# A state-space block: taps of TensorE for two quarters of the convolution, another order on ScalarE, and a quarter of the scan's drive on GpSimd

## The edit

In the first stage the last quarter, too, is convolved by TensorE with the tap weights, so VectorE convolves two quarters instead of three. The buffers of the series (`tiny`, `mask`) become one for each quarter. ScalarE runs the squares and logarithms of the first three quarters before it turns to the last quarter's silu, and ends with a small exponential. The product du is made by VectorE for all quarters, no longer by GpSimd for three of them. The sums of the quantized weights go to another PSUM bank, and the gates use banks 2 and 3.

In the scan the drive's last quarter of columns (128 of 512, in both halves) is made by GpSimd from an SBUF copy of the B row, which ScalarE makes two steps ahead; VectorE makes the other three quarters, and waits for that copy as well.

```diff
-        PROJ = {(1, 0): 0, (1, 1): 2, (2, 0): 0, (2, 1): 2, (3, 0): 3, (3, 1): 0}
-        CONV = (1, 3)
-        ORDER = [(1, 0), (1, 1), (2, 0), (2, 1), (3, 0), (3, 1)]
+        PROJ = {(1, 0): 0, (1, 1): 2, (2, 0): 0, (2, 1): 2}
+        CONV = {(0, 0): 1, (0, 1): 3, (3, 0): 1, (3, 1): 0}
+        ORDER = [(1, 0), (1, 1), (2, 0), (2, 1)]
...
-                def conv(h):
+                def conv(q, h):
 
                     pe.wait_ge(s_tap, h + 1)
-                    dst, src = seqs(ub[:, CONV[h], :]), seqs(w["QT"][:, quarter(0)])
+                    dst, src = seqs(ub[:, CONV[q, h], :]), seqs(w["QT"][:, quarter(q)])
                     for s in range(4):
...
-                        pe.wait_ge(s_si, 8)
                     wait(pe, s_g, n - 1)
                     m = 2 + n // Q
-                    pe.matmul(ub[:, 1 + n % 2, :], W[:, m * P:(m + 1) * P], w["QT"][:, quarter(n % Q)], start=True,
+                    pe.matmul(ub[:, 2 + n % 2, :], W[:, m * P:(m + 1) * P], w["QT"][:, quarter(n % Q)], start=True,
                               stop=True).then_inc(s_gm, 1)
 
                 pe.wait_ge(s_w, 144)
                 project(0)
-                conv(0)
+                conv(0, 0)
                 project(1)
                 project(2)
-                conv(1)
+                conv(0, 1)
+                project(3)
                 pe.wait_ge(s_one, 3)
-                pe.wait_ge(s_wsum, 3)
-                pe.matmul(zb[:, 0, 0:3], ones[:], wsum[:], start=True, stop=True).then_inc(s_wm, 1)
-                project(3)
                 x_dbl(0)
-                project(4)
-                pe.wait_ge(s_wr, 1)
                 step_sizes(0)
                 x_dbl(1)
-                project(5)
                 step_sizes(1)
+                pe.wait_ge(s_si, 4)
+                pe.wait_ge(s_wsum, 3)
+                pe.matmul(ub[:, 3, 0:3], ones[:], wsum[:], start=True, stop=True).then_inc(s_wm, 1)
                 x_dbl(2)
+                conv(3, 0)
                 step_sizes(2)
+                pe.wait_ge(s_dc, 3)
+                conv(3, 1)
                 x_dbl(3)
                 step_sizes(3)
+                pe.wait_ge(s_wr, 1)
...
                 def square(q):
 
                     act.wait_ge(s_e, q + 1)
-                    wait(act, s_sp, q - 1)
-                    act.activation(tiny[:, q % 2], neg[:, :, quarter(q)], ACT.Square, bias=third[:, 0:1],
+                    act.activation(tiny[:, q], neg[:, :, quarter(q)], ACT.Square, bias=third[:, 0:1],
                                    scale=0.5).then_inc(s_sq, 1)
 
...
-                silu(0, 0, CONV[0])
+                silu(0, 0, CONV[0, 0])
                 act.wait_ge(s_dc, 1)
                 silu(1, 0)
                 act.wait_ge(s_dc, 2)
                 silu(1, 1)
                 act.wait_ge(s_cm, 2)
-                silu(0, 1, CONV[1])
+                silu(0, 1, CONV[0, 1])
                 act.wait_ge(s_dc, 3)
                 silu(2, 0)
                 x_rows(0)
@@ -1622,33 +1614,33 @@
                 silu(2, 1)
                 z_parts(0)
                 x_rows(1)
-                act.wait_ge(s_dc, 5)
-                silu(3, 0)
                 z_parts(1)
-                act.wait_ge(s_dc, 6)
-                silu(3, 1)
                 exp(0)
+                act.wait_ge(s_one, 3)
+                square(0)
                 exp(1)
                 x_rows(2)
+                square(1)
                 act.activation(v["a"][:], v["a"][:], ACT.Exp).then_inc(s_a, 1)
-                act.wait_ge(s_one, 3)
-                square(0)
                 z_parts(2)
+                exp(2)
+                square(2)
+                log(0)
+                log(1)
+                log(2)
+                for h in range(2):
+                    act.wait_ge(s_cm, 3 + h)
+                    silu(3, h, CONV[3, h])
                 x_rows(3)
-                square(1)
-                exp(2)
                 z_parts(3)
                 exp(3)
-                log(0)
-                log(1)
-                square(2)
-                log(2)
                 square(3)
                 log(3)
                 for n in range(2 * Q):
                     act.wait_ge(s_gm, n + 1)
-                    act.activation(v["gate"][:, n // Q, quarter(n % Q)], ub[:, 1 + n % 2, :],
+                    act.activation(v["gate"][:, n // Q, quarter(n % Q)], ub[:, 2 + n % 2, :],
                                    ACT.Silu).then_inc(s_g, 1)
+                act.activation(junk[:, 0:2], cb[:], ACT.Exp)
...
-                for q in range(Q - 1):
-                    pool.wait_ge(s_sp, q + 1)
-                    pool.tensor_tensor(v["du"][:, :, quarter(q)], v["delta"][:, :, quarter(q)],
-                                       v["u"][:, :, quarter(q)], ALU.mult)
                 clear(pool, old)
...
-                    link(dve.copy_predicated(delta, mask[:, q % 2], tiny[:, q % 2]))
+                    link(dve.copy_predicated(delta, mask[:, q], tiny[:, q]))
                     dve.tensor_tensor(delta, delta, v["du"][:, :, quarter(q)], ALU.add).then_inc(s_sp, 1)
+                    dve.wait_ge(s_sp, q + 1)
+                    dve.tensor_tensor(v["du"][:, :, quarter(q)], delta, v["u"][:, :, quarter(q)], ALU.mult)
 
                 dve.wait_ge(s_w, 144)
                 for h in range(2):
@@ -1717,12 +1707,11 @@
                     last.then_inc(s_tap, 1)
                 for n in range(4):
                     conv(n)
+                    if n == 2:
+                        rows_lo(0)
+                rows_lo(1)
                 dve.wait_ge(s_wm, 1)
-                dve.tensor_scalar(wscale[:], zb[:, 0, 0:3], 1.0 / (D * FD), 1e-5, ALU.mult, ALU.max).then_inc(s_wr, 1)
-                rows_lo(0)
-                conv(4)
-                conv(5)
-                rows_lo(1)
+                dve.tensor_scalar(wscale[:], ub[:, 3, 0:3], 1.0 / (D * FD), 1e-5, ALU.mult, ALU.max).then_inc(s_wr, 1)
                 dve.wait_ge(s_wr, 1)
                 link(dve.reciprocal(wrec[:], wscale[:]))
                 for k in range(3):
@@ -1730,21 +1719,18 @@
                 link(last)
                 link(dve.tensor_scalar(raw[:], raw[:], ROUND - 1.0, ROUND + 1.0, ALU.max, ALU.min))
                 dve.tensor_scalar(wq[:], raw[:], ROUND, None, ALU.subtract)
+                series(0)
                 rows_lo(2)
-                series(0)
-                rows_lo(3)
+                series(1)
                 dve.wait_ge(s_a, 2)
                 dve.tensor_scalar(v["a"][:], v["a"][:], -1.0, None, ALU.mult)
-                series(1)
+                series(2)
                 softplus(0)
                 softplus(1)
-                series(2)
+                rows_lo(3)
                 softplus(2)
                 series(3)
                 softplus(3)
-                dve.wait_ge(s_sp, Q)
-                dve.tensor_tensor(v["du"][:, :, quarter(Q - 1)], v["delta"][:, :, quarter(Q - 1)],
-                                  v["u"][:, :, quarter(Q - 1)], ALU.mult)
...
+    DCOL = 3 * SBLK // 4
...
+                def b_rows(i):
+
+                    act.wait_ge(s_bm, i + 1)
+                    wait(act, s_dp, i - 1)
+                    act.activation(bs[:, i % 2, :], Bp[:, DCOL:], ACT.Copy).then_inc(s_b, 1)
+
+                b_rows(0)
+                b_rows(1)
                 act.wait_ge(s_z, 1)
...
                     wait(act, s_hc, i - 1)
                     act.activation(cs[:, i % 2, :], Cp[:], ACT.Copy).then_inc(s_c, 1)
+                    if i + 2 < NSTEP:
+                        b_rows(i + 2)
...
                 def drive(i):
 
                     k, n = steps[i]
-                    dve.wait_ge(s_bm, i + 1)
+                    dve.wait_ge(s_b, i + 1)
                     wait(dve, s_h, i - 1)
-                    dve.tensor_tensor(dB[:, i % 2], v["du"][:, :, block(k)], both(Bp[:]), ALU.mult).then_inc(s_db, 1)
+                    dve.tensor_tensor(dB[:, i % 2, :, 0:DCOL], v["du"][:, :, k * SBLK:k * SBLK + DCOL],
+                                      both(Bp[:, 0:DCOL]), ALU.mult).then_inc(s_db, 1)
 
                 def scan(i):
 
                     dve.wait_ge(s_da, i + 1)
                     dve.wait_ge(s_db, i + 1)
+                    dve.wait_ge(s_dp, i + 1)
                     wait(dve, s_hc, i - 1)
                     dve.tensor_tensor_scan(flat(H[:, i % 2]), flat(dA[:, i % 2]), flat(dB[:, i % 2]), 0.0, ALU.mult,
                                            ALU.add).then_inc(s_h, 1)
@@ -1884,7 +1884,18 @@
                     y = v["du"][:, :, block(k)]
                     pool.tensor_tensor(y, y, v["gate"][:, :, block(k)], ALU.mult)
 
+                def drive(i):
+
+                    k, n = steps[i]
+                    pool.wait_ge(s_b, i + 1)
+                    wait(pool, s_h, i - 1)
+                    pool.tensor_tensor(dB[:, i % 2, :, DCOL:], v["du"][:, :, k * SBLK + DCOL:(k + 1) * SBLK],
```

(29 more changed lines are left out.)

## The program it belongs to

```python
def mamba_block(x, in_proj_w, conv_w, conv_b, x_proj_w, dt_proj_w, dt_proj_b, A_log, D, out_proj_w):
    u, res = jnp.split(x @ in_proj_w.T, 2, axis=-1)
    u = silu(causal_conv_of_4_taps(u, conv_w) + conv_b)
    x_dbl = u @ x_proj_w.T
    dt, Bm, Cm = jnp.split(x_dbl, [DT_RANK, DT_RANK + D_STATE], axis=-1)
    delta = jax.nn.softplus(dt @ dt_proj_w.T + dt_proj_b)
    A = -jnp.exp(A_log)
    deltaA = jnp.exp(delta[..., None] * A)
    deltaBu = delta[..., None] * Bm[:, :, None, :] * u[..., None]
    def step(h, inp):
        dA, dBu, Ct = inp
        h = dA * h + dBu
        return (h, jnp.einsum('bdn,bn->bd', h, Ct))
    _, ys = jax.lax.scan(step, h0, xs)
    y = jnp.transpose(ys, (1, 0, 2)) + u * D
    y = y * jax.nn.silu(res)
    return y @ out_proj_w.T
```

## Baseline

| what | value |
|---|---|
| median of 3 runs | 1680.36 us (1679.5 to 1681.5) |
| profiled execution, its own time | 1686.9 us |
| span of its trace | 1685.2 us |
| mean granted TensorE clock | 0.892 |
| busy: PE / DVE / ACT / POOL | 80% / 66% / 52% / 51% |
| first stage in the trace | from about 1091 to 1160 us |
| scan stage in the trace | from about 1160 to 1405 us |

### Its profile

One profiled execution on the slowest core, in us unless ns is written; L12 is line 12 of the kernel. 1 busy time (PEld: TensorE's weight loads), 2 busy tenths in 40 slices (PEclk: granted clock), 3 DMA queues, 4 the chain that ended last, 5 costly groups with the idle time before them and its releaser, 6 DMA issues. The chain is left out here.

```text
span 1685.2 us, 28423 instructions
## 1 busy us (share of the span) xinstructions
PE 1352.9 (80%) x8143; PEld 1044.7 (62%) x8146; DVE 1119.1 (66%) x2439; ACT 869.0 (52%) x2065; POOL 853.1 (51%) x972
## 2 busy tenths in 40 slices
PE   5999999583884599999999999775887784637994
PEld 4888988462663499999999999521222233324663
DVE  5767776636335567677677676569999995874444
ACT  4767776441232366667666676565544544721221
POOL 4445554321764466566566566314666663023552
PEclk8999999675997699999999999876989997557997
DMA  3222221321112100000000000100000002020113
GB/s 83 61 62 63 69 63 47 58 84 51 46 44 62 54 19 23 19 20 19 17 21 21 18 18 8 46 0 1 0 1 0 0 0 100 1 75 24 36 39 90
DMA packets 91846, 61.60 MB, mean 37 GB/s; under 512 B 13299, under 2 KB 85881, under 8 KB 91762
## 3 DMA queue, kind: packets, MB, share of 16 engines
q1 hardware_dynamic: 86194, 51.12, 11.2%
q0 software_dynamic: 4992, 9.32, 2.1%
q10 hardware_dynamic: 576, 0.13, 0.0%
HBM read 43.71 MB, written 17.73 MB: 36 GB/s over the span
## 5 line engine op out<-in xcount | busy, mean ns | idle before, releaser
L633 POOL TENSOR_TENSOR x_probs<-x_probs,x_recip_den 128x578 f32<-128x578 f32 (+1 forms) x192 | 213.9, 1114 | 228.2 <-DVE x_recip_den L541 228.2
L1891 POOL TENSOR_TENSOR ss_states_c<-ss_states,ss_c_rows 128x1024 f32<-128x1024 f32 x64 | 151.4, 2366 | 85.8 <-DVE ss_states L1859 77.7
L1809 PE MATMUL ss_y_ps<-ss_states_c,all_ident 128*128 128x512 f32 x256 | 135.2, 653 | 45.0 <-POOL ss_states_c L1891 36.0
L310 PE MATMUL x_probs_T_ps<-all_ident,x_probs 128*96 128x128 f32 (+2 forms) x1152 | 161.1, 277 | 11.6 <-POOL x_probs L633 4.7
L424 ACT ACTIVATE x_probs_T_hi<-x_probs_T_ps 97x768 fp32r<-97x768 f32 x128 | 103.9, 811 | 102.6 <-PE x_probs_T_ps L310 102.6
L560 DVE TENSOR_TENSOR x_probs_T_lo<-x_probs_T_ps,x_probs_T_hi 97x768 fp32r<-97x768 f32 x128 | 122.5, 957 | 49.8 <-ACT x_probs_T_hi L424 47.3
L310 PEld LDWEIGHTS x_probs_T_ps<-all_ident,x_probs 128*96 128x96 f32 (+2 forms) x1152 | 135.7, 138 | 27.0 <-issue 12.2
L1859 DVE TENSOR_TENSOR_SCAN ss_states<-ss_decay,ss_drive 128x1024 f32<-128x1024 f32 x64 | 146.0, 2282 | 0.0
L415 ACT ACTIVATE x_probs<-x_scores,x_neg_max 128x289 f32<-128x289 f32 x256 | 125.8, 500 | 4.5 <-DVE x_neg_max L534 3.0
L275 PE MATMUL x_keys_T_ps<-all_QT,all_M 128*128 (+1 forms) x768 | 110.5, 290 | 13.0 <-PEq L735 6.6
L323 PE MATMUL x_values_ps<-x_probs_T_hi,x_ctx_rows_hi 96*128 96x256 f32 (+1 forms) x384 | 119.1, 310 | 1.2 <-DVE x_probs_T_lo L560 0.8
(11 more groups left out here) (437 smaller groups left out, 3611.9 us busy)
## 6 DMA issues: line engine op xcount, KB each, us to landing
x_ctx_rows<-in_ctx SPq DMA_DIRECT2D x64, 96.0 KB
kv_a<-x_normed_rows SPq DMA_DIRECT2D x64, 96.0 KB
x_ctx_rows<-kv_a SPq DMA_DIRECT2D x64, 96.0 KB
moe1w_w_in_T<-in_moe_w_in_T SPq DMA_DIRECT2D x8, 512.0 KB, 7.3
x_ctx_rows<-in_ctx SPq DMA_DIRECT2D x64, 32.5 KB
kv_b<-x_normed_rows SPq DMA_DIRECT2D x64, 32.5 KB
x_ctx_rows<-kv_b SPq DMA_DIRECT2D x64, 32.5 KB
moe0w_w_in_T<-in_moe_w_in_T SPq DMA_DIRECT2D x8, 256.0 KB, 4.5
```

The source lines that it names most:

```text
L310: last = pe.transpose(Tp[0:rows[c], o // 512, o % 512:o % 512 + P], Pr[:, par(j), r, cols[c]:cols[c] + rows[c]], w["ident"][:])
L633: pool.tensor_tensor(Pr[:, par(j)], Pr[:, par(j)], RD[:, par(j), :].rearrange("p (r o) -> p r o", o=1).to_broadcast([P, 2, KEYS]), ALU.mul ...
L1809: last = pe.matmul(Yp[:, h, :], w["ident"][:], HC[:, i % 2, h, :], start=(n == 0), stop=(n == NS - 1))
L1891: pool.tensor_tensor(HC[:, i % 2], H[:, i % 2], both(cs[:, i % 2, :]), ALU.mult).then_inc(s_hc, 1)
```

## A guess before measuring

VectorE was taken to limit the scan and to set the end of the stage before it. The sum was 1680.4 - 4 (first stage) - 16.6 (scan steps) + 3 (block ends) = 1663 us, range 1653 to 1676.

## Timing with the edit

Faster: a run takes 0.50% less time than it did.

| | before | changed |
|---|---|---|
| median | 1682.64 us (20 runs, 1679.5 to 1689.7) | 1675.28 us (20 runs, 1668.2 to 1684.0) |
| ratio | | 0.9950, 95% interval 0.9937 to 0.9963 |
| profiled execution, its own time | 1686.9 us | 1671.7 us |
| first stage in the trace (first projection to the scan's first spread of B) | 69.6 us | 74.0 us |
| scan in the trace (first spread to VectorE's last pass) | 241.6 us | 230.6 us |

The change is faster by 0.5%, some 8.4 us by the ratio (the two medians lie 7.4 us apart), where 17.4 us were forecast. The scan gave 11 us in this pair of traces; the first stage, forecast to be 4 us shorter, is 4.4 us longer.

The account below looks back on a forecast made before the run.

Parts of the forecast that it names:

- The drive: In the scan: VectorE's drive, cut to three quarters of its columns, falls from 1221 ns to perhaps 0.95 us.
- GpSimd's quarter: In the scan: GpSimd's added product for a quarter of the drive takes an estimated 0.6 to 0.75 us.
- the saving of an ordinary scan step: In the scan: each of the 64 steps falls by 0.26 us, 16.6 us saved.
- The feared ring of ScalarE and TensorE: Scan rival: the new copy closes a ring at over 3.6 us, 0.1 to 0.2 us a step slower; slower 0.07.
- the loss beside GpSimd: In the first stage: GpSimd's products slow VectorE's addition and two masks, costing about 5 us.
- a convolution of VectorE: In the first stage: two convolutions of four half-width passes leave VectorE, some 2.5 us each.
- VectorE's relief: In the first stage: VectorE sheds about 6 us, counting three added products of about 1.2 us.
- in the stage before, VectorE sets the end: In the stage before the scan: VectorE ends last, so work taken from it shortens the stage; 4 us kept.
- the longer order of the last quarter: In the first stage: the last quarter waits for a longer ScalarE order, two more table loads; 4 us kept.
- The term: First stage's part of the sum: 4 us shorter.
- The scan's term: Scan's part of the sum: 16.6 us saved over 64 steps, less about 3 us.
- only 3 were set aside, for the ends of blocks: In the scan: about 3 us lost where GpSimd has no slack for its three gate products between blocks.

## Looking back

### Why the prediction was wrong: the first stage

**What held.** The drive was put at 0.95 us and measured 0.954; GpSimd's quarter at 0.6 to 0.75 and measured 0.745; the saving of an ordinary scan step at 0.26 us, and steps went from 3.53 to 3.26. The feared ring of ScalarE and TensorE at over 3.6 us did not close. GpSimd's product of delta and u did slow VectorE (an addition of 1.23 us took 3.22 and two masks of 0.69 us took 2.72 each). With du on VectorE in the old order the first stage took 66.7 us instead of 69.6; 0.6 of these 2.9 us were gained ahead of VectorE's first softplus pass, and 2.3 behind it, by the move. The forecast put the loss beside GpSimd at about 5 us and a convolution of VectorE at 2.5; these rows give 6.1 and the trace 2.9, so VectorE's relief was not overstated.

**The step that failed** is "in the stage before, VectorE sets the end" (the stage before the scan), carried over to the new order. In the kernel before that held: the scan's first spread of B follows 0.3 us behind the end of VectorE's last du, and ScalarE's last gate had ended 4 us sooner:

```profile
1155.61 0.60 ACT L1650 ACTIVATE ssmi_gate<-si_u_ps 128x512 f32<-128x512 f32 x1 [0.26 <-PE si_u_ps L1538]
...
1159.06 1.22 DVE L1746 TENSOR_TENSOR ssm_du<-ssmi_delta,ssmi_u 128x1024 f32<-128x1024 f32 x1
...
1160.59 0.76 PE L1792 MATMUL ss_b_ps<-ssmi_bc,ssmi_sel 64*128 64x512 f32 x1 [5.01 <-PEq L1488]
```

In the changed kernel VectorE did end sooner (66.8 us after the stage's first projection instead of 69.3), but the stage took 74.0 us, and 73.3 in a second kernel with the same stage and the old scan, instead of 69.6 and 69.5. Its end had passed to a chain of ScalarE and TensorE whose last links are the gates (72.2 us instead of 65.2) and a table load. The prediction had seen the longer order of the last quarter and kept 4 of 6 us for it, but did not work out when the gates would end. The term was forecast as -4 us and measured +4.1, by the means of two traces each; these 8 us are most of the 9 us by which the total missed (17.4 us forecast, 8.4 measured).

**The main cause** is one moved line. VectorE subtracts the low part of the first quarter's B and C rows ahead of its fourth convolution, and the rows are not there yet: it idles 2.24 us, and with the subtraction itself the convolution starts 3.0 us late. So the silu behind that convolution waits 3.80 us on ScalarE, the second quarter's rows follow late, and TensorE, idle for 3.86 us, makes the step sizes at its lower clock, in 3.78 us instead of 1.98. With that line alone behind the fourth convolution again the second quarter's step sizes were ready 4.8 us sooner, and the first stage took 67.2 us instead of 74.0. The clock in the same part of the stage, 20 to 30 us in, reads (busy per engine, PEclk, DMA; the changed kernel first, then the one with the line moved):

```profile
1102.90:1112.90 10.00, 8.01 (x11) 3.41 (x12) 4.23 (x8) 6.69 (x8) 0.00 (x0) 0.51 0.00 0
```

```profile
1107.70:1117.70 10.00, 8.12 (x22) 3.54 (x21) 7.14 (x12) 8.71 (x10) 0.00 (x0) 1.00 0.00 0
```

TensorE is equally busy, 8.0 and 8.1 us of 10, and did 11 matmul instructions against 22, at a granted clock of 0.51 (its level of 1.2 GHz) and of 1.00 (2.4 GHz). Filling TensorE's idle time with two of the gate products, VectorE's wait left as it was, also brought the product down, to 2.20 us, and with three of eight gates off the end the stage took 67.8 us. Of those 6.2 us, 1.8 are the earlier start of the last quarter's step sizes, 1.8 their product at the full clock (1.98 us instead of 3.78), and 2.6 the shorter tail.

About 5 of the line's 6.8 us are shown by this chain. The other 1.8 are the last quarter's product, 3.78 us in the changed kernel and 1.98 with the line moved (granted clock 0.50 and 1.00), and they may be chance: with du of three quarters back on GpSimd, the line still ahead and the second quarter's product as slow as ever, the last product took 1.98 us. It took 3.78 in the kernel before as well, so the 2.4 us by which 67.2 lies under 69.6 may be mostly that product. The timed runs agree with 5 us but do not prove them: ratio to before 0.9921 (0.9885 to 0.9957) with the line moved, 0.9950 (0.9937 to 0.9963) without.

**VectorE's relief was worth nothing in the new order.** With du of three quarters back on GpSimd an addition of VectorE took 3.22 us again and the stage 72.9 us, no longer than without: VectorE waits 3.5 to 4.2 us for ScalarE's last square in any case. The forecast counted work taken from an engine that was about to lose the end. The other pieces it named, the last quarter's longer order and the table loads (eight in the changed stage, against four there and one at the scan's start), lie on the chain, but cost little once the line is back: 67.2 us, against 66.7 in the old order with du moved.

**The scan's term was mis-sized.** Forecast -13.6 us, measured -10.0 (231.0 us as the mean of six traces with the new scan, 241.0 of two with the old). Ordinary steps give 64 x 0.265 = 17 us; 7 us go elsewhere, and only 3 were set aside, for the ends of blocks. One place it had not is the scan's start. At 1163 to 1169 us the granted clock is 0.50, and the copy of the B row hangs behind TensorE:

```profile
1170.85 3.78 PE L1797 MATMUL ss_y_ps<-ss_states_c,all_ident 128*128 128x512 f32 x4
1170.95 0.28 ACT L1819 ACTIVATE ss_b_rows<-ss_b_ps 128x128 f32<-128x128 f32 x1 [2.90 <-PE ss_b_ps L1780]
...
1171.26 0.95 DVE L1850 TENSOR_TENSOR ss_drive<-ssm_du,ss_b_ps 128x768 f32<-128x768 f32 x1 [1.41 <-ACT ss_b_rows L1819]
...
1172.43 2.29 DVE L1859 TENSOR_TENSOR_SCAN ss_states<-ss_decay,ss_drive 128x1024 f32<-128x1024 f32 x1 [0.21 <-ACT ss_decay L1828]
```

Here two steps took 4.86 and 4.49 us, 2.8 us over the ordinary. With the old scan the first steps, also at a clock of 0.50, kept to 3.53 in one trace and took 3.91 and 4.76 in the other; over all traces the start costs 1.3 to 3 us with the new scan and 0 to 1.6 with the old, in which the decays did not stand behind the spread of B. At the ends of blocks GpSimd does lack slack, as forecast:

```profile
1338.72 2.37 POOL L1885 TENSOR_TENSOR ssm_du<-ssm_du,ssmi_gate 128x1024 f32<-128x1024 f32 x1
...
1341.04 0.73 POOL L1892 TENSOR_TENSOR ss_drive<-ssm_du,ss_b_rows 128x256 f32<-128x256 f32 x1
...
1341.98 2.29 DVE L1859 TENSOR_TENSOR_SCAN ss_states<-ss_decay,ss_drive 128x1024 f32<-128x1024 f32 x1 [1.21 <-POOL ss_drive L1892]
```

The scan waits 1.21 us for GpSimd's quarter, which stood behind the gate product. The three ends of blocks cost 8.3 to 11.5 us over ordinary steps in six traces with the new scan and 5.9 to 7.8 in two with the old. Two traces with the new scan, the changed kernel's among them, show two slow steps soon after a block end as well (4.0 and 4.8 us). No run took these parts of the 7 us apart.

**The sum.** By the traces -10.0 + 4.1 = -5.9 us; the timed runs give -8.4 (-6.2 to -10.6). The 2 to 3 us between are not explained; the rest of the program moves by more from one execution to the next. The loss of 4 us in the first stage rests on the traces: timed with the new first stage alone the kernel took 1.0000 of the time before (0.9977 to 1.0023), which leaves room for a loss of up to 3.9 us and for none.

### What to carry to other kernels

Before counting what a change takes off the engine that ends a stage, check which engine ends next and by how little: here ScalarE's gates ended only 4 us ahead of VectorE's last product, and an order that delayed them by 7 us turned a gain into a loss. In a stage where engines hand small pieces round, an instruction put ahead of its input stops more than its own engine: 2.24 us of waiting on VectorE cost about 5 us (almost 7 in the pair of traces), because the delay left TensorE idle and its next product ran at half the clock. When totals scatter by several microseconds, compare the length of the stage in the traces.

### What the runs showed of the hardware

An addition of VectorE with two operands in SBUF and a product of GpSimd take turns: in the kernel with du back on GpSimd the product began at 1133.90 and ended at 1137.13, and the addition, 1.23 us alone, began at 1134.99 and ended at 1138.21, some 1.1 us after the product. That product took 3.23 us: it had begun beside VectorE's predicated copy, which ended at 1134.96. The next product, beside no such pass, took 2.34. In the changed scan GpSimd's state product takes 2.37 us beside VectorE's drive and recurrence, and these keep the 0.95 and 2.28 us that they take ahead of GpSimd's first state product; these two passes of VectorE each have one operand in PSUM. The Trainium skill states this in "SBUF — State Buffer", section "SBUF: two separate sides": a VectorE operation with two SBUF inputs and a GpSimd operation that reads SBUF hold a shared port pair in turn, for a whole instruction. The trace agrees, with the 3.22 us above.

A table load of ScalarE took 1.28 us and the next activation began 1.29 us after the load's start (1139.17 and 1140.46 us in the changed trace). The Trainium skill, "ScalarE: Activation LUTs", section "What ACT_TABLE_LOAD costs", gives 1283 ns for the load and about 1380 ns more for a drain; the load agrees, while the activation before ended within 0.02 us of the load's start, so no drain shows here.
